# Six local-attention layers behind one causal layer: where three pieces of work stand in their streams

**Profiler page.** The page is one execution under the profiler, slowest core; times in us unless marked ns, Lnnn a source line. Parts: engine busy times, 40 slices in busy tenths (PEclk is TensorE's granted clock), DMA queues, the critical chain, the costliest instruction groups (busy, mean ns, idle before and its releaser), DMA issues. The chain is left out here.

```text
span 4492.0 us, 154324 instructions
## 1 busy us (share of the span) xinstructions
PE 3747.8 (83%) x66385; PEld 2744.8 (61%) x66640; DVE 3137.0 (70%) x5691; ACT 2565.8 (57%) x4223; POOL 2202.2 (49%) x1110
## 2 busy tenths in 40 slices
PE   3488788648888889888888888898898898988886
PEld 2133333337776777666767667676677776776764
DVE  7366666457777777777777777777777777777774
ACT  2144444435666666656666666666676666766563
POOL 1100000046665756666556666565666656665552
PEclk7599898869999999999999999999999999999998
DMA  2322221013221122111122111221113211211112
GB/s 81 50 33 32 34 31 26 20 48 81 53 53 47 49 73 64 47 49 47 49 80 55 50 47 49 81 53 50 49 47 86 53 47 49 54 49 47 49 50 69
DMA packets 161071, 233.71 MB, mean 52 GB/s; under 512 B 43158, under 2 KB 69396, under 8 KB 158612
## 3 DMA queue, kind: packets, MB, share of 16 engines
q1 hardware_dynamic: 160404, 223.89, 20.6%
HBM read 49.31 MB, written 10.49 MB: 13 GB/s over the span
## 5 line engine op out<-in xcount | busy, mean ns | idle before, releaser
L1555 POOL TENSOR_TENSOR qkr<-byc,rn 128x1024 f32<-128x1024 f32 x384 | 722.9, 1904 | 868.3 <-DVE rn L640 858.4
L1548 POOL TENSOR_TENSOR byc<-byc,bys 128x1024 f32<-128x1024 f32 x384 | 906.5, 2384 | 247.0 <-DVE byc L1362 247.0
L559 DVE TENSOR_REDUCE mx<-p_max 128x1 f32<-128x512 f32 (+3 forms) x768 | 397.5, 553 | 282.7 <-PE p_max L412 153.2
L1571 POOL TENSOR_TENSOR xs_lo<-h_t,xs_hi 64x512 fp32r<-64x512 f32 x96 | 112.6, 1173 | 857.7 <-ACT xs_hi L1235 853.9
L546 ACT ACTIVATE p_t<-p_exp 128x1024 f32<-128x1024 f32 (+1 forms) x320 | 290.0, 938 | 419.4 <-PE p_exp L441 303.3
L1001 PEld LDWEIGHTS ptr<-pT,v_win 64*64 64x64 f32 x18432 | 394.7, 136 | 184.9 <-issue 180.1
L912 PE MATMUL pa<-w_hi,xs_hi 128*128 128x512 f32 x768 | 337.6, 440 | 169.0 <-ACT sq L1145 126.8
L1001 PE MATMUL ptr<-pT,v_win 64*64 64x32 f32 x18432 | 426.6, 222 | 62.3 <-issue 62.1
L1012 PEld LDWEIGHTS psc<-oT,wo_s 128*128 128x128 f32 x3072 | 393.1, 204 | 124.5 <-issue 121.8
L1012 PE MATMUL psc<-oT,wo_s 128*128 128x128 f32 x3072 | 407.6, 289 | 65.7 <-ACT oT L1202 65.3
L1370 DVE TENSOR_REDUCE ss<-sq 128x16 f32<-128x1024 f32 x384 | 461.6, 1214 | 0.0
(11 more groups left out here) (160 smaller groups left out, 8336.9 us busy)
## 6 DMA issues: line engine op xcount, KB each, us to landing
v_win<-v_s SPq DMA_DIRECT2D x768, 128.0 KB, 2.4
v_win<-v_s SPq DMA_DIRECT2D x768, 64.0 KB, 2.0
q_stack<-qk_parts SPq DMA_DIRECT2D x144, 64.0 KB
k_stack<-qk_parts SPq DMA_DIRECT2D x144, 64.0 KB
wqkv_in<-in_L_ffn_Wqkv SPq DMA_DIRECT2D x6, 1536.0 KB
qk_parts<-parts SPq DMA_DIRECT2D x16, 384.0 KB, 3.0
rot_next<-c_rotary SPq DMA_DIRECT2D x6, 1024.0 KB
fs<-h_t SPq DMA_DIRECT2D x48, 128.0 KB, 2.3
```

Of the source, the lines that this page charges most:

```text
L559: dve.tensor_reduce(mx[:, c0 // 512, h, I:I + 1], p_max[:, n % 2, 0:c1 - c0], X, ALU.max)\
L1548: pool.tensor_tensor(byc[:, j % 2, part, :], byc[:, j % 2, part, :], bys[:, part, :], ALU.add).then_inc(added, 1)
L1555: pool.tensor_tensor(qkr[:, part, :].rearrange("p (h d) -> p h d", d=HD), byc[:, j % 2, part, :].rearrange("p (h d) -> p h d", d=HD), rn[: ...
```

**Timings so far.**

- median of 3 runs: 4498.8 us (4489.14 to 4511.42)
- the profiled execution: 4493.88 us, span 4492.0 us, mean granted TensorE clock 0.94
- busy, share of the span: TensorE 83%, its weight loads 61%, VectorE 70%, ScalarE 57%, GpSimd 49%
- causal stage, 200 to 800 us: TensorE busy 80 to 85% of each 100 us, VectorE 60 to 65%, granted clock 0.84 to 0.93
- layers, 1000 to 4000 us: TensorE busy 89%, VectorE 74%, granted clock 0.97 to 0.98

**Reference program.**

```python
scores = einsum('bhid,bhjd->bhij', q, k) / sqrt(8) + alibi        # q, k, v from layernorm(x)
x = x + softmax(where(causal, scores, -inf)) @ v @ o_w            # causal block
h = layernorm(x)
for i in range(6):
    h = local_attention(rotary(l2norm(q)), rotary(l2norm(k)), v) @ Wo[i] + h   # q, k, v = shift(h) @ Wqkv[i]
    s = shift(h)
    xn = (s - s.mean(-1)) / sqrt(var(s) + 1e-5) * g[i] + bln[i]
    a, gate = split(xn @ W1[i] + b1[i])
    h = a * gelu(gate) @ W2[i] + b2[i] + h
out = x + h
```

**Change tried.** In the causal block the first 16 of the 48 pieces of a quad (LEAD) are made two quads ahead, behind step 16 of 20; the other 32 are made one quad ahead within the first 15 steps, and the turn of the maxima stands behind step 16 of the quad ahead of their use. TensorE and VectorE run through the sequences unrolled, without a loop. In the layers VectorE makes the feed-forward deviation (k = 1) at the front of its slot, ahead of the rotation, and TensorE makes the down projection (k = 3) behind the values of the block behind, with VectorE's addition of it behind the row sums.

```diff
--- before.py
+++ after.py
@@ -288,8 +288,9 @@
     PACKS = [[(0, 0)], [(1, 0), (7, 7 * P)], [(2, 0), (6, 6 * P)], [(3, 0), (5, 5 * P)], [(4, 0)]]
     NP = len(PACKS)
     NPI = 4 * len(PIECES)
-    HEAD = 6
-    TURN_AT = [NPI - 6] * (QUADS - 1) + [NPI - 18]
+    LEAD = 16
+    LAST = 15
+    TURN = 16
     ctx = ExitStack()
     with ctx:
         def sb(name, shape, dt=F32):
@@ -486,45 +487,51 @@
                     mm = pe.matmul(p_pv[:, i * P:(i + 1) * P], onT[:, i * P:(i + 1) * P], wo[:, :], start=True, stop=True)
                 mm.then_inc(proj_a, 1)
 
-            def quad(b, q, ahead):
-
-                after = (b, q + 1) if q + 1 < QUADS else (b + 1, 0)
-                done = [0]
-
-                def pieces(upto):
-                    while ahead and done[0] < upto:
-                        max_piece(*after, done[0])
-                        done[0] += 1
-
-                first, last = HEAD, TURN_AT[q]
-                pieces(first)
+            def following(b, q, by):
+
+                G = b * QUADS + q + by
+                return (G // QUADS, G % QUADS) if G < B * QUADS else None
+
+            def quad(b, q):
+
+                one, two = following(b, q, 1), following(b, q, 2)
+                done = [LEAD, 0]
+
+                def pieces(of, i, upto):
+                    while of is not None and done[i] < upto:
+                        max_piece(*of, done[i])
+                        done[i] += 1
+
                 for k in range(NP):
                     for h in range(4):
+                        at = 4 * k + h
                         scores_t(b, q, k, h)
-                        pieces(first + (last - first) * (4 * k + h + 1) // (4 * NP))
+                        pieces(one, 0, min(NPI, LEAD + (NPI - LEAD) * (at + 1) // LAST))
+                        if at == TURN and one is not None:
+                            turn_max(*one)
+                        if at > TURN:
+                            pieces(two, 1, 3 * (at - TURN))
                     if k >= 1:
                         pv(b, q, k - 1)
                 pv(b, q, NP - 1)
-                pieces(last + 3)
+                pieces(two, 1, 11)
                 turn_o(b, q)
                 if q == QUADS - 1:
-                    pieces(last + 6)
+                    pieces(two, 1, 13)
                     turn_all(b)
-                    pieces(last + 9)
+                    pieces(two, 1, 15)
                     out_proj(b)
-                pieces(NPI)
-                if ahead:
-                    turn_max(*after)
+                pieces(two, 1, LEAD)
 
             pe.wait_ge(wo_in, START + 16)
             for n in range(NPI):
                 max_piece(0, 0, n)
             turn_max(0, 0)
-            with pe.Fori(0, B - 1) as b:
+            for n in range(LEAD):
+                max_piece(0, 1, n)
+            for b in range(B):
                 for q in range(QUADS):
-                    quad(b, q, True)
-            for q in range(QUADS):
-                quad(B - 1, q, q + 1 < QUADS)
+                    quad(b, q)
 
         @block.scalar
         def _(act):
@@ -597,33 +604,34 @@
                 dve.sem_inc(dve_gate, 1)
                 dve.tensor_copy(vc[:, :, :, :], va[:, bass.ds(b * NB, NB), :, :]).then_inc(v_cur, 1)
 
-            def quad(b, q, ahead):
-                after = (b, q + 1) if q + 1 < QUADS else (b + 1, 0)
-                at = TURN_AT[q] + 3
-                if ahead:
-                    maxima(*after, 0, at)
+            def following(b, q, by):
+                G = b * QUADS + q + by
+                return (G // QUADS, G % QUADS) if G < B * QUADS else None
+
+            def quad(b, q):
+                one, two = following(b, q, 1), following(b, q, 2)
+                if one is not None:
+                    maxima(*one, LEAD, NPI)
+                    merge(*one)
+                if two is not None:
+                    maxima(*two, 0, 11)
                 normalise(b, q)
+                if two is not None:
+                    maxima(*two, 11, LEAD)
                 if q == QUADS - 1:
-                    if ahead:
-                        maxima(*after, at, at + 8)
                     dve.wait_ge(proj_a, START + b + 1)
                     xb = x_all[:, bass.ds(b * NB, NB), :]
                     dve.tensor_tensor(xb, xb, p_pv[:, :].rearrange("p (i n) -> p i n", n=P), ALU.add).then_inc(x1_ok, 1)
-                    if ahead:
+                    if b + 1 < B:
                         take_v(b + 1)
-                        at += 8
-                if ahead:
-                    maxima(*after, at, NPI)
-                    merge(*after)
 
             take_v(0)
             maxima(0, 0, 0, NPI)
             merge(0, 0)
-            with dve.Fori(0, B - 1) as b:
+            maxima(0, 1, 0, LEAD)
+            for b in range(B):
                 for q in range(QUADS):
-                    quad(b, q, True)
-            for q in range(QUADS):
-                quad(B - 1, q, q + 1 < QUADS)
+                    quad(b, q)
 
 
 BASE = 16
@@ -1051,7 +1059,7 @@
                         mlp_up(M, t, 0)
                 elif k == 2:
                     mlp_up(M, t, 1 + part)
-                elif part == 0:
+                elif part == 1:
                     mlp_down(M, t)
 
             def slot(n, j, ahead=True, body=True, behind=True, feed=True, fed=True, swap=None, fresh=None):
@@ -1474,6 +1482,8 @@
                 nc_, jc = (n, j - 1) if j > 0 else (n - 1, NB - 1)
                 k, M, t = piece(n, j)
                 bm = b if j >= 5 else before
+                if feed and k == 1:
+                    mlp_deviation(M)
                 if ahead:
                     if swap is not None and j == 7:
                         dve.wait_ge(w_rot, BASE + swap + 1)
@@ -1482,8 +1492,6 @@
                     sums(na, ja, 0)
                     sums(na, ja, 1)
                     floors(na, ja)
-                if feed and k == 1:
-                    mlp_deviation(M)
                 if body:
                     maxima(n, j)
                 if feed:
```

**Estimate beforehand.** TensorE was taken to set the pace in both stages, losing short waits on VectorE. Gains of about 75, 43 and 53 us sum to about 170 us, giving 4330 us, 8 times in 10 between 4265 and 4415 us.

**After the run.** Slower: a run takes 1.6% more time than it did.

The changed kernel takes 4563.7 us (median of 4 runs, 4546.2 to 4586.6) where the kernel before takes 4494.0 us: a ratio of 1.0155, with a 95% interval of 1.0096 to 1.0214. It is slower by 70 us where 170 us of gain were forecast.

The account below looks back on a forecast made before the run.

Parts of the forecast that it names:

- The deviation: Slots with k = 1: VectorE idles at the slot's front, so the deviation fits there; about 0.9 us x 48 = 43 us gained.
- the spread's wait of 1.03 us: Slots with k = 1: the spread waits 1.03 us for the deviation before the change; about 0.9 us a slot expected back.
- The down projection: Slots with k = 3: placed behind the values, it fills TensorE's 1.28 us idle before the output projection; about 53 us gained.
- its addition leaves the path: Slots with k = 3: VectorE's 0.75 us addition of the down projection leaves the path, part of about 1.1 us x 48.
- The causal stage: Maxima made before the quad ends: some 4 us less at 12 ends inside sequences, 9 us at 3 between; about 75 us.
- The strongest way to the other side: p_max bank stalls cancel the causal gain, k = 3 values wait 2 us for windows, losing 90 against 43 us: about 4545 us.

**Why the prediction was wrong.**

The main cause of the slowdown: at the front of its slot the feed-forward deviation runs while GpSimd scales the next block's queries and keys and divides the probabilities, and VectorE's two products of two SBUF tensors are held until GpSimd's operation ends. Their medians are 771 and 1828 ns, where 164 and 161 ns are the medians before; all their lengthening adds up to 82 us against 8. The rotation, the first link of the slot's chain (rotation, square, projection of the values, scores), therefore starts about 2 us late, 48 times. With the deviation alone put back the kernel took 4459.5 us, 0.9951 of the kernel before and by the ratios 92 us less than the changed one; with the deviation left in front and only GpSimd's division made to wait for it, 4466.8 us, 0.9926 of the kernel before and 103 us less than the changed one.

- **The deviation (forecast: 43 us gained; measured: 92 us lost).** The step that failed is "at the slot's front VectorE idles anyway, so the deviation fits there". The idle time was real, but it was 1.26 us on the mean ahead of the rotation of these slots, and the deviation at its old place took 1.59 us (median, first product to last scaling). That length came, besides, from a place where GpSimd had just ended an operation: there the products met one in 5 of 48 slots. At the front GpSimd is busy, and from the first product to the rotation it took 3.27 us on the mean. The Trainium skill's GPSIMD Engine Reference, section Specifications, says that GpSimd's SBUF interfaces are shared with VectorE, with contention for VectorE instructions that have two SBUF inputs or use a two-port mode. This trace agrees for the first kind: 161 ns alone, 1828 ns beside a GpSimd operation of 1.91 us, ending with it.
- **What followed from it.** TensorE's idle time ahead of a projection that waits for the squares rose from 126.8 to 214.7 us in all, and the granted clock in the interval k = 1 (from the rotation in a slot with k = 1 to that in the next) fell from 0.984 to 0.944. So that interval, relieved of the deviation, was hardly shorter (18.21 and 18.03 us).
- **The size of that term.** The prediction priced what the spread's wait of 1.03 us would give back, and put the deviation's time at the front at nothing. With GpSimd's division out of the way the first half came: the interval k = 1 fell from 18.21 to 17.36 us, 0.85 us, and VectorE's maxima of the scores started 8.25 instead of 8.99 us behind the rotation. But from the first product to the rotation it still took 2.01 us, and the interval that ends with the deviation rose from 16.82 to 17.36 us. What is left is 0.31 us x 48 = 15 us, not 43. Measured by the ratios the move is then worth 0.9951 - 0.9926 = 0.25%, about 11 us, and since their 95% intervals overlap, that gain itself is not clear of noise.
- **The down projection (forecast: 53 us gained; measured: 27 us lost).** "Behind the values the down projection fills that idle time" failed for TensorE. Between the scores and the values, 128 short matmuls each, the down projection had stood over a gap in TensorE's own issue. With the two side by side that gap comes out: idle time of the matmuls put down to issue at the values of these slots rose from nothing to 60.9 us. With only TensorE's part put back it was nothing again, and the kernel got 61 us faster. The other half of the step, "its addition leaves the path", was right: with VectorE's late addition and TensorE's old order the interval k = 3 is 17.06 us, against 17.53 with both old, 0.47 us x 48 = 23 us (the first of these two kernels had the deviation in front besides).
- **The causal stage (forecast: 75 us gained; measured: 49 us).** The mechanism was right, a term was mis-sized. Between sequences the interval from one normalisation to the next fell from 53.4 to 44.1 us, the 9 us foreseen. Inside a sequence it fell from 40.0 to 37.8 us on the mean, 2.2 us and not 4, and more than half of that sum came from the last two quads of the stage (15.0 of 25.7 us). The 4.7 us from the normalisation to the issue of the DMA were not bare: TensorE made other pieces of scores in them. Its idle time at all 15 ends of a quad, before the change, was 15.0 us for the merge (L567), 5.7 us for the split (L572) and 16.9 us for the DMA, 2.5 us an end (us in total, times, longest):

```profile
PE p_max L412 <- DVE mx L559: 56.0, 108, 1.6
PE p_exp L444 <- DMA q_stack<-mparts: 16.9, 13, 4.9
PE p_max L421 <- DVE mx L567: 15.0, 15, 1.0
...
PE p_max L412 <- DVE mrow L572: 5.7, 12, 0.6
```

After the change only 2.5 us of these three are left (for the split), but the larger wait stays, that for VectorE's reductions of the pieces, and a wait for ScalarE has come:

```profile
PE p_max L413 <- DVE mx L566: 60.3, 124, 1.6
PE p_pv L475 <- ACT ot L555: 10.1, 15, 1.1
```

- **The strongest way to the other side** named the values drawn forward in k = 3, and was right in the place. It gave another reason (windows of v that had not landed), and it did not see the larger loss at all, because it held the deviation's 43 us for safe. That its 4545 us lie near the measured 4563.7 us is luck: it gave the causal stage nothing, where 49 us were gained, and the deviation a gain, where 92 us were lost.

The parts, -1.1% (causal), +0.6% (down projection) and +2.0% (deviation), make up the measured +1.5% by construction, since each is the step from one kernel of a chain to the next. What TensorE lacks in the time put down to issue is not tested by these runs. The trace points to its instructions: at the values of the changed kernel all 137 idle times of over 0.4 us without a releaser ended 1.19 to 1.61 us behind a 16 KB transfer on the queue that carries instructions.

**What to carry to other kernels.**

Before an operation is moved into another engine's idle time, look at what GpSimd does in that stretch: here a VectorE product of two SBUF tensors, 128x4 elements small, lasted until the end of the GpSimd operation that it met. If an operation has to stand at the head of the slot's chain, order GpSimd's work behind it; one wait gave back 103 us here. An idle stretch of VectorE is worth only its length: 1.59 us of work did not fit into 1.26 us. And a long operation between two runs of short matmuls may be hiding a gap in issue, so that moving it away shows the gap rather than saving the time.

**What the runs showed of the hardware that was not expected.**

A VectorE product of 128x4 elements took 1.83 us instead of 0.16 beside GpSimd, in 32 of 48 cases of the changed kernel, and its end stood 0.02 us behind that of GpSimd's operation each time. Column-wise tensor-scalar operations of one element were not held (261 to 273 ns, and 202 to 216 ns, in 192 cases each), while a tensor-scalar operation of 128 columns with one SBUF tensor was held whenever it met a GpSimd operation (34 of 192 cases, up to 1254 ns against a median of 277). Reductions from SBUF kept their length beside GpSimd (1.21 to 1.22 us for the row sums of the probabilities, with GpSimd busy or not), and so did operations with a PSUM input, as the rotation's (a median of 0.68 us each way). In the slots with k = 2, where scores and values stand side by side in both kernels, the idle time put down to issue at the values was 2.7 us a slot before the change already, matmuls and weight loads added, against 0.8 us in k = 3.
